# Half of the final sums of an expert layer on TensorE instead of GpSimd

## The chip, the cores and the metric

The kernel runs on one core of one Trainium2 chip. The metric is device time of one execution in microseconds (us), lower is better. Before the change three runs took 312.62, 312.9 and 315.28 us, median 312.9.

## What is computed

A small vision tower over 128 images in fp32: patch embedding (shift, convolution, layer norm, dense), 8-head attention, a layer norm, then a routed expert layer with 16 experts over 2048 tokens of 128 numbers, and a last layer norm.

```
h = tok(x)
h = layernorm(h + attn(h))
out = 0
for e in range(16):
    g = silu(xf @ W1[e]) * (xf @ W3[e])
    out = out + tw[:, e:e+1] * (g @ W2[e])
h = layernorm(h + out)          # eps 1e-5, over the 128 numbers of a token
```

## The kernel before

Everything is written out by hand for each engine, with semaphores. SyncE (`sp`) and ScalarE (`ac`) issue the plain DMAs, GpSimd (`pool`) the indirect ones. After attention, the tokens are scattered into a list per expert, and a loop over tiles of 128 list entries runs the experts; in unrolled bodies of eight steps TensorE does the up and down products, ScalarE the silu, VectorE the gating and weighting, and GpSimd adds the 128 result rows of each tile to `sums_even` or `sums_odd` in HBM by a scatter with addition (L499, L500), even steps to the one, odd steps to the other. `sums_even` also holds the residual.

The final stage is what the change touches. `acc` is a view of the SBUF tensor `wall`, `acc[:, a, t, :]`, with a = 0 for the even and 1 for the odd sums, and t = 0 to 15 the tile of 128 tokens. The tiles are taken in four quarters h of four tiles. In order:

- SyncE waits for the last even scatter and loads four quarters of `sums_even` (3, 0, 1, 2), waits for the last odd scatter and loads quarters 3 and 1 of `sums_odd` (L408); ScalarE loads quarters 0 and 2 of `sums_odd` (L718). Each quarter has a semaphore `sums_in[h]`.
- GpSimd adds odd to even for quarter 3, then quarter 2 (L520, raising `summed[1]`, `summed[0]`); VectorE does so for quarters 0 and 1 (L1080).
- ScalarE waits for `summed[1]` and takes mean and variance of quarter 3's four tiles (L724, L728, L731). VectorE takes bn_stats of tiles 0 to 7 (L1084), waits for `summed[0]`, takes those of tiles 8 to 11 (L1087), and aggregates (L1090).
- VectorE waits for ScalarE's variances, adds eps (L1093, called the scale step below), makes the inverse root with three Newton rounds (L777 to L785) and the shift (L1097).
- VectorE and ScalarE rescale the sixteen tiles by the tables `LAST_DVE` and `LAST_ACT`, one group of tiles per quarter (L1101, L737), and SyncE issues one output DMA per quarter when both engines' groups are done (L419).

TensorE has nothing to do in the final stage: its program ends with the down product of the last expert step (L1423). `keep_clock(n)`, used between attention and the experts, issues n matmuls of 384 columns, ident by `wqkv`, into bank 0 and nobody reads them. Banks 0 to 3 hold the up products, 5 and 6 the down products, 7 the transposed input; bank 4 isn't used by the expert loop.

Of the kernel before, what the change touches and what calls it, by code (L numbers as in the profile page):

```python
# [13 lines left out]
ALU = mybir.AluOpType  # L14
ACT = mybir.ActivationFunctionType
# [6 lines left out]
D = 128  # L22
# [24 lines left out]
MAXT = P  # L47
EARLY_STEPS = 8
EARLY = EARLY_STEPS + 2
LAST_DVE = ((0, 1, 2), (4, 5), (8, 9, 10), (12, 13))  # L50
LAST_ACT = ((3,), (6, 7), (11,), (14, 15))
FIRST_SCATTERS = 16
EARLY_QUARTERS = 2
POOL_QUARTERS = 2
# [12 lines left out]
def build_program(nc, xmain, xrim, taps, wrim, conv_b, gamma, beta, dense_w, dense_b, wqkv_t,  # L67
# [4 lines left out]
    with ctx:  # L72
        def sb(name, shape, dt=F32):
            return ctx.enter_context(nc.sbuf_tensor(name, shape, dt))

        def sem(name):
            return ctx.enter_context(nc.semaphore(name))

        bank = [ctx.enter_context(nc.psum_tensor(f"bank{i}", [P, 512], F32)) for i in range(8)]
# [11 lines left out]
        ident = sb("ident", [P, P])  # L91
# [15 lines left out]
        wqkv = sb("wqkv", [P, 3 * D])  # L107
# [5 lines left out]
        st6b = sb("st6b", [P, TILES, 6])  # L113
        mvb = sb("mvb", [P, TILES, 2])
        rstdb = sb("rstdb", [P, TILES])
        shift = sb("shift", [P, TILES])
# [84 lines left out]
        act = kvflat[:, 1536:1536 + 2 * HID].rearrange("p (s t) -> p s t", s=2)  # L201
# [4 lines left out]
        acc = wall[:, 0:2 * TILES * D].rearrange("p (a t d) -> p a t d", a=2, t=TILES)  # L206
# [69 lines left out]
        sums_in = [sem(f"sums_in{h}") for h in range(4)]  # L276
        summed = [sem("summed0"), sem("summed1")]
        fin_act = sem("fin_act")
# [9 lines left out]
        fin_ok = sem("fin_ok")  # L288
# [4 lines left out]
        def wait_blocks(eng, q):  # L293
# [4 lines left out]
            else:  # L298
                eng.wait_ge(kv_in, 64 * POOL_QUARTERS + 128 * (q + 1 - POOL_QUARTERS))
                eng.wait_ge(kv_pool, 64 * POOL_QUARTERS)  # L300

        block = ctx.enter_context(nc.Block())

        @block.sync
        def _(sp):
# [108 lines left out]
            sp.wait_ge(added[1], rest * (8 * U) + (8 * U + 32))  # L414
            load_sums(1, (3, 1))
            for h in range(4):
                sp.wait_ge(fin_ok, h + 1)
                sp.wait_ge(fin_act, h + 1)
                sp.dma_start(out[:, 4 * h:4 * h + 4, :], acc[:, 0, 4 * h:4 * h + 4, :]).then_inc(out_done, 16)  # L419
            sp.wait_ge(out_done, 64)  # L420

# [1 line left out]
        def _(pool):  # L423
# [68 lines left out]
            def add_results(j, u):  # L492

                s = u % 2
                pool.wait_ge(yw_ok, j * U + (u + 3))
                pool.wait_ge(added[s], j * (8 * U) + (u // 2 * 16 + 32))

                pool.wait_ge(carried, j * U + (u + 1))
                pool.tensor_tensor(waited[:, s:s + 1], mark[:, :], mark[:, :], ALU.add).then_inc(carried, 1)  # L499
                pool.indirect_dma_start(  # L500
                    out=sums[s], out_offset=bass.IndirectOffsetOnAxis(ap=ids[:, u:u + 1].bitcast(U32), axis=0),
                    in_=yw[:, u, :], in_offset=None, bounds_check=TOKENS + P - 1,
                    compute_op=ALU.add).then_inc(added[s], 16)
# [10 lines left out]
                    add_results(j, u)  # L514
            for u in range(U):
                add_results(rest, u)

            for h in (3, 2):
                pool.wait_ge(sums_in[h], 32)
                pool.tensor_tensor(acc[:, 0, 4 * h:4 * h + 4, :], acc[:, 0, 4 * h:4 * h + 4, :],  # L520
                                   acc[:, 1, 4 * h:4 * h + 4, :], ALU.add).then_inc(summed[h - 2], 1)

        @block.scalar
        def _(ac):
# [196 lines left out]

            ac.wait_ge(summed[1], 1)
            for t in range(4):
                last = ac.activation(act[:, 0, t * D:(t + 1) * D], acc[:, 0, 12 + t, :], ACT.Copy, scale=1 / D,  # L724
                                     accum_out=mvb[:, 12 + t, 0:1])
            last.then_inc(mean_ok, 1)
            ac.wait_ge(mean_ok, 1)
            ac.activation(minus_mean[:, :], mvb[:, 12:16, 0], ACT.Copy, scale=-(D ** -0.5)).then_inc(mean_ok, 1)  # L728
            ac.wait_ge(mean_ok, 2)
            for t in range(4):  # L730
                last = ac.activation(act[:, 1, t * D:(t + 1) * D], acc[:, 0, 12 + t, :], ACT.Square,  # L731
                                     bias=minus_mean[:, t:t + 1], scale=D ** -0.5, accum_out=mvb[:, 12 + t, 1:2])
            last.then_inc(var_act, 1)
            ac.wait_ge(shift_ok, 1)
            for tiles in LAST_ACT:
                for t in tiles:
                    last = ac.activation(acc[:, 0, t, :], acc[:, 0, t, :], ACT.Identity, bias=shift[:, t:t + 1],  # L737
                                         scale=rstdb[:, t:t + 1])
                last.then_inc(fin_act, 1)

        @block.vector
        def _(dve):
            c = [0]

            def step(inst):

                inst.then_inc(dve_s, 1)
                c[0] += 1

            def settled():  # L750
                dve.wait_ge(dve_s, c[0])
# [237 lines left out]
            for t in range(TPQ):  # L989
                last = nc.vector.tensor_scalar(x1[:, (NQ - 1) * TPQ + t, :], ATT[:, t * P:(t + 1) * P], mvb[:, t, 0:1],  # L990
                                               rstdb[:, t:t + 1], ALU.subtract, ALU.mult)
# [89 lines left out]
                                             acc[:, 1, 4 * h:4 * h + 4, :], ALU.add))  # L1081
            settled()
            for t in range(8):
                step(nc.vector.bn_stats(st6b[:, t, :], acc[:, 0, t, :]))  # L1084
            dve.wait_ge(summed[0], 1)
            for t in range(8, 12):
                step(nc.vector.bn_stats(st6b[:, t, :], acc[:, 0, t, :]))  # L1087
            settled()
            for t in range(12):
                step(nc.vector.bn_aggr(mvb[:, t, :], st6b[:, t, :]))  # L1090
# [7 lines left out]
                                           in1=rstdb[:, :], op0=ALU.mult, op1=ALU.mult).then_inc(shift_ok, 1)  # L1098
            for tiles in LAST_DVE:
                for t in tiles:  # L1100
                    last = nc.vector.tensor_scalar(acc[:, 0, t, :], acc[:, 0, t, :], mvb[:, t, 0:1],  # L1101
                                                   rstdb[:, t:t + 1], ALU.subtract, ALU.mult)
                last.then_inc(fin_ok, 1)

        @block.tensor
        def _(pe):
            T = nc.tensor
# [48 lines left out]
            tile = lambda a: (lambda t: a[:, t * P:(t + 1) * P])  # L1156


            def keep_clock(n):


                for _ in range(n):
                    T.matmul(bank[0][:, 0:3 * D], ident[:, :], wqkv[:, :], start=True, stop=True)  # L1163

            def norm_back(q):
                pe.wait_ge(yn_ok, q + 1)
# [217 lines left out]
            value_fills(3, range(6, 8))  # L1384
            x1_turned(2)
            keep_clock(1)
            probs_back(3)
            router(2)
# [4 lines left out]
            context_back(3)  # L1393
            attention_out(3)
            keep_clock(6)
            x1_turned(NQ - 1)
            keep_clock(2)
            router(NQ - 1)
            table_rows(1)
# [4 lines left out]
            def x_transpose(i, s, loads):  # L1404
                pe.wait_ge(xtile_in[s], loads)
                T.transpose(bank[7][:, 0:P], xin[:, s, :], ident[:, :]).then_inc(xt_ps, 1)  # L1406

            def expert(i, experts):
                return pe.value_load(experts[0:1, bass.ds(i, 1)], min_val=0, max_val=E - 1)

            def up(i, s):

                pe.wait_ge(xt_ok, i + 1)
                pe.wait_ge(wc_ok, i + 1)
                for c8 in range(2 * HC):
                    last = T.matmul(bank[2 * s + c8 // HC][:, c8 % HC * P:(c8 % HC + 1) * P],  # L1416
                                    wcur[:, s, c8 * P:(c8 + 1) * P], xT[:, s, :], start=True, stop=True)
                last.then_inc(up_ps, 1)

            def down(i, s, e):  # L1420
                pe.wait_ge(gu_ok, i + 1)
                for c4 in range(HC):
                    last = T.matmul(bank[5 + s][:, 0:D], guT[:, s, c4, :],  # L1423
                                    wall[:, bass.ds(e * WEXP + 2 * HID + c4 * D, D)],
                                    start=(c4 == 0), stop=(c4 == HC - 1))
                last.then_inc(y_ps, 1)
# [9 lines left out]
            def steps(j, experts, last=False):  # L1436


                for u in range(U):
                    s = u % 2  # L1440
                    i = j * U + u
                    e_down = expert(i, experts)
                    if not last or u + 1 < U:
                        up(i + 1, 1 - s)
                    if not last or u + 2 < U:
                        x_transpose(i + 2, s, j * (16 * U) + (64 + 32 * (u // 2)))
                    pe.wait_ge(yw_ok, i + 1)
                    down(i, s, e_down)
# [5 lines left out]
            with pe.Fori(EARLY_STEPS // U, rest) as j:  # L1454
                steps(j, expert_row)
            steps(rest, expert_row, last=True)


def host_layout(x, conv_w):
# [60 lines left out]
```

## Time and profile before

| | |
|---|---|
| median of three runs | 312.9 us |
| profiled execution, its own time | 313.32 us |
| its span | 311.6 us |
| TensorE matmul busy | 257.7 us (83%) |
| VectorE busy | 147.1 us (47%) |
| GpSimd busy | 155.5 us (50%) |
| ScalarE busy | 126.5 us (41%) |
| mean granted TensorE clock | 0.91 |

The span is the time between the first and the last instruction of the profiled execution, the rest of its time lies around it. Busy shares are averages over stages with different limits: TensorE's 83% says nothing of the last 27 us, in which it does nothing. The granted clock is a share of 2.4 GHz and takes two levels, 1.00 and 0.50; a mean between them is a mix. A matmul on fp32 data shows in the trace as two MATMUL records. The profile's line numbers are those of the kernel before; the change shifts them by a few.

### The profile page before, as it was taken

Reading aid. Unit: us, or ns where it says so; the run is one execution under the profiler, and the core shown is the slowest. Engines: PE = TensorE matmul, PEld = TensorE weight load, DVE = VectorE, ACT = ScalarE, POOL = GpSimd, SP = SyncE. Lnnn points to the kernel's source line nnn. Section 1 sums busy time; section 2 is a strip of 40 time slices with the busy share of each in tenths; the row PEclk is TensorE's granted clock in tenths of the full one; section 3 lists DMA queues with packets and bytes.
Section 4 is the critical chain, followed back from the end, with each engine's and each line's share of the span. In section 5 each row is a group of like instructions: output and inputs, shape, how many; then the busy total and the mean of one; then the engine's idle time right before and its main releaser. Section 6 shows DMA issues by size and latency. Waiting matters only on the chain.

```text
span 311.6 us, 7260 instructions
## 1 busy us (share of the span) xinstructions
PE 257.7 (83%) x2211; PEld 226.4 (73%) x2212; DVE 147.1 (47%) x552; ACT 126.5 (41%) x220; POOL 155.5 (50%) x182
## 2 busy tenths in 40 slices
PE   7588998997999697999878978899999999994000
PEld 7576786896779554876557968799999999994000
DVE  3212050063744365269995433345555555553085
ACT  1003247138124712640325545255665656650043
POOL 8400201530017731776777778786665666657030
PEclk9979999997799958797999999799999999998555
DMA  7989686850059705960133534355334433432813
GB/s 275 307 256 328 171 297 266 255 147 0 2 81 315 282 5 83 396 231 15 44 80 90 117 73 56 47 62 61 48 46 54 54 49 49 50 48 25 231 47 135
DMA packets 35134, 40.32 MB, mean 129 GB/s; under 512 B 10565, under 2 KB 29284, under 8 KB 34722
## 3 DMA queue, kind: packets, MB, share of 16 engines
q1 hardware_dynamic: 23728, 32.80, 34.4%
q0 software_dynamic: 8640, 5.63, 13.1%
q10 hardware_dynamic: 2738, 1.54, 1.8%
q8 instruction: 15, 0.25, 0.3%
q14 instruction: 13, 0.11, 0.1%
HBM read 27.99 MB, written 12.40 MB: 130 GB/s over the span
## 4 chain that ended last, share of the span: by engine, by line
PE 56%; DMA 16%; DVE 11%; ACT 7%; issue 3%; SPq 2%; ACTq 1%; POOL 1%; DVEq 0%; POOLq 0%
PE bank L1416 19%; PE bank L1423 8%; PE bank L1128 7%; DMA wqkv<-in_wqkv_t 6%; PE bank L1239 5%; DMA sums_odd<-kvblk,ids 4%; PE bank L1257 3%; ACT vblk L607 3%; DMA vblk<-lists 3%; PE bank L1227 2%; PE bank L1201 2%; PE bank L1153 2%; DMA wall<-sums_odd 2%; PE bank L1198 2%; PE bank L1406 1%
## 5 line engine op out<-in xcount | busy, mean ns | idle before, releaser
L476 POOL DMA_INDIRECT lists<-rows,idx x64 | 63.0, 985 | 55.6 <-DVE idx L915 37.1
L1416 PE MATMUL bank<-kvblk 128*128 128x128 f32 x640 | 79.9, 279 | 1.6 <-ACT kvblk L686 0.7
L1416 PEld LDWEIGHTS bank<-kvblk 128*128 128x128 f32 x640 | 76.0, 195 | 3.3 <-issue 2.4
L681 ACT ACTIVATE kvblk<-bank 128x512 f32<-128x512 f32 x40 | 23.9, 597 | 54.3 <-PE bank L1416 52.7
L686 ACT ACTIVATE kvblk<-wall 128x1024 f32 x40 | 42.2, 1057 | 6.8 <-issue 2.8
L1423 PE MATMUL bank<-wall,kvblk 128*128 x320 | 42.9, 277 | 0.7 <-DVE kvblk L1013 0.7
L1423 PEld LDWEIGHTS bank<-wall,kvblk 128*128 128x128 f32 x320 | 38.9, 192 | 1.3 <-issue 1.1
L500 POOL DMA_INDIRECT sums_even<-kvblk,ids x20 | 31.3, 1563 | 10.7 <-POOL waited L499 7.0
L500 POOL DMA_INDIRECT sums_odd<-kvblk,ids x20 | 31.5, 1573 | 8.8 <-issue 8.1
L1128 PE MATMUL bank<-wconv,wall 128*128 128x128 f32 (+2 forms) x256 | 32.5, 285 | 3.6 <-DMA wall<-in_xrim 3.6
L1128 PEld LDWEIGHTS bank<-wconv,wall 128*128 128x128 f32 (+2 forms) x256 | 31.3, 201 | 5.5 <-issue 5.5
L1013 DVE TENSOR_TENSOR kvblk<-kvblk,bank 128x512 f32<-128x512 f32 x40 | 27.5, 687 | 8.7 <-ACT kvblk L681 8.6
L1009 DVE COPY kvblk<-bank 128x128 f32<-128x128 f32 x40 | 11.7, 292 | 37.3 <-PE bank L1406 37.3
L607 ACT ACTIVATE vblk<-bank 128x512 f32<-128x512 f32 x32 | 19.1, 604 | 20.9 <-PE bank L1239 20.8
L1239 PEld LDWEIGHTS bank<-ident,kvblk 128*128 128x128 f32 x128 | 21.1, 248 | 6.7 <-ACT vblk L607 2.9
L1239 PE MATMUL bank<-ident,kvblk 128*128 128x128 f32 x128 | 23.9, 336 | 2.3 <-DMA kvblk<-kvT 1.6
L460 POOL DMA_DIRECT2D kvblk<-kvT x8 | 4.1, 524 | 40.3 <-issue 23.6
L769 DVE BATCH_NORM_STATS2 st6b<-bank 128x6 f32<-128x128 f32 x32 | 7.1, 285 | 32.5 <-PE bank L1128 31.6
L1068 DVE TENSOR_SCALAR kvblk<-bank,vblk 128x128 f32<-128x128 f32 x40 | 14.0, 351 | 6.1 <-DVE ids L1065 5.2
L499 POOL TENSOR_TENSOR waited<-mark 1x1 f32<-1x1 f32 x40 | 9.4, 235 | 13.8 <-DVE kvblk L1068 12.6
L1406 PE MATMUL bank<-ident,kvblk 128*128 128x128 f32 x40 | 11.1, 278 | 3.4 <-DMA vblk<-lists 3.4
L1163 PE MATMUL bank<-wqkv,ident 128*128 128x384 f32 x36 | 13.8, 527 | 0.0
(202 smaller groups left out, 308.1 us busy)
## 6 DMA issues: line engine op xcount, KB each, us to landing
wall<-in_wexp SPq DMA_DIRECT2D x16, 768.0 KB
wall<-in_xmain SPq DMA_DIRECT2D x3, 1536.0 KB, 6.7
kvblk<-lists SPq DMA_DIRECT2D x40, 64.0 KB
wall<-in_taps SPq DMA_DIRECT2D x2, 960.0 KB, 7.1
wall<-in_xmain SPq DMA_DIRECT2D x2, 768.0 KB, 9.0
wall<-in_xrim SPq DMA_DIRECT2D x4, 384.0 KB, 10.1
kvblk<-kvT SPq DMA_DIRECT2D x24, 64.0 KB
sums_odd<-filler SPq DMA_DIRECT2D x1, 1088.0 KB, 9.9
```

What stands on the lines that cost most here:

```text
L476: pool.indirect_dma_start(out=lists, out_offset=bass.IndirectOffsetOnAxis(ap=idx[:, q, n:n + 1].bitcast(U32), axis=0), in_=rows[:, q * TPQ ...
L500: pool.indirect_dma_start(out=sums[s], out_offset=bass.IndirectOffsetOnAxis(ap=ids[:, u:u + 1].bitcast(U32), axis=0), in_=yw[:, u, :], in_ ...
L607: ac.activation(vblk[:, 4 * f:4 * f + 4, :], VT[f % 2][:, :].rearrange("p (i d) -> p i d", d=D), ACT.Copy).then_inc(vt_act, 1)
L681: ac.activation(act[:, s, :], bank[2 * s][:, :], ACT.Silu).then_inc(act_ok, 1)
L686: ac.activation(wcur[:, s, :], wall[:, bass.ds(e * WEXP, 2 * HID)], ACT.Copy).then_inc(wc_ok, 1)
L1013: nc.vector.tensor_tensor(guT[:, s, :, :].rearrange("p c t -> p (c t)"), act[:, s, :], bank[2 * s + 1][:, :], ALU.mult).then_inc(gu_ok, 1)
L1068: nc.vector.tensor_scalar(yw[:, u, :], bank[5 + s][:, 0:D], meta[:, bass.ds((j * U + u) * META + e, 1)], float(G ** -0.5), ALU.mult, ALU.m ...
L1128: last = T.matmul(CONV[q][:, t * D:(t + 1) * D], xcol[0:k, s, ch, t * P:(t + 1) * P], wconv[0:k, ch, :], start=(ch == 0 and t == 0), stop= ...
L1239: last = T.transpose(VT[f % 2][:, (i % 4) * D:(i % 4 + 1) * D], kvblk[:, :, 0, i], ident[:, :])
L1406: T.transpose(bank[7][:, 0:P], xin[:, s, :], ident[:, :]).then_inc(xt_ps, 1)
L1416: last = T.matmul(bank[2 * s + c8 // HC][:, c8 % HC * P:(c8 % HC + 1) * P], wcur[:, s, c8 * P:(c8 + 1) * P], xT[:, s, :], start=True, stop ...
L1423: last = T.matmul(bank[5 + s][:, 0:D], guT[:, s, c4, :], wall[:, bass.ds(e * WEXP + 2 * HID + c4 * D, D)], start=(c4 == 0), stop=(c4 == HC ...
```

## The change

GpSimd's two adds go. TensorE gets, behind its last expert step, 30 calls of the filler matmul into bank 4, and then for quarter 3 and quarter 2 two matmuls each with the identity, which sum even and odd into bank 1 and bank 0. A function `total(t)` names where tile t's sum lies: SBUF for tiles 0 to 7, the banks for 8 to 15. The statistics and the rescaling read there. In the rescaling, tile 11 goes to VectorE and tiles 12, 13 to ScalarE, so that each bank is read by one engine only; SyncE's waits for the outputs follow.

```diff
-LAST_DVE = ((0, 1, 2), (4, 5), (8, 9, 10), (12, 13))
-LAST_ACT = ((3,), (6, 7), (11,), (14, 15))
+LAST_DVE = ((0, 1, 2), (4, 5), (8, 9, 10, 11))
+LAST_ACT = ((3,), (6, 7), (12, 13, 14, 15))
...
+        def total(t):
+            return acc[:, 0, t, :] if t < 8 else bank[t // 4 - 2][:, t % 4 * D:(t % 4 + 1) * D]
...
             for h in range(4):
-                sp.wait_ge(fin_ok, h + 1)
-                sp.wait_ge(fin_act, h + 1)
+                if h < 3:
+                    sp.wait_ge(fin_ok, h + 1)
+                if h != 2:
+                    sp.wait_ge(fin_act, min(h + 1, 3))
                 sp.dma_start(out[:, 4 * h:4 * h + 4, :], acc[:, 0, 4 * h:4 * h + 4, :]).then_inc(out_done, 16)
...
-            for h in (3, 2):
-                pool.wait_ge(sums_in[h], 32)
-                pool.tensor_tensor(acc[:, 0, 4 * h:4 * h + 4, :], acc[:, 0, 4 * h:4 * h + 4, :],
-                                   acc[:, 1, 4 * h:4 * h + 4, :], ALU.add).then_inc(summed[h - 2], 1)
...
             for tiles in LAST_ACT:
                 for t in tiles:
-                    last = ac.activation(acc[:, 0, t, :], acc[:, 0, t, :], ACT.Identity, bias=shift[:, t:t + 1],
+                    last = ac.activation(acc[:, 0, t, :], total(t), ACT.Identity, bias=shift[:, t:t + 1],
...
             for tiles in LAST_DVE:
                 for t in tiles:
-                    last = nc.vector.tensor_scalar(acc[:, 0, t, :], acc[:, 0, t, :], mvb[:, t, 0:1],
+                    last = nc.vector.tensor_scalar(acc[:, 0, t, :], total(t), mvb[:, t, 0:1],
...
-            def keep_clock(n):
+            def keep_clock(n, b=0):
                 for _ in range(n):
-                    T.matmul(bank[0][:, 0:3 * D], ident[:, :], wqkv[:, :], start=True, stop=True)
+                    T.matmul(bank[b][:, 0:3 * D], ident[:, :], wqkv[:, :], start=True, stop=True)
...
             steps(rest, expert_row, last=True)
+            keep_clock(30, 4)
+            for h in (3, 2):
+                pe.wait_ge(sums_in[h], 32)
+                for a in range(2):
+                    last = T.matmul(bank[h - 2][:, :], ident[:, :],
+                                    acc[:, a, 4 * h:4 * h + 4, :].rearrange("p t d -> p (t d)"),
+                                    start=(a == 0), stop=(a == 1))
+                last.then_inc(summed[h - 2], 1)
```

At the end of TensorE's program, the last down product of the expert loop is followed by the program's end. Before:

```order
L1423 ISA [waits gu_ok,yw_ok]
L1423 MATMUL bank<-wall,kvblk 128x128
L1423 ISA
L1423 MATMUL bank<-wall,kvblk 128x128
L72 UNCONDITIONAL_BRANCH
```

And of the change, the same place:

```order
L1424 MATMUL bank<-wall,kvblk 128x128
L1164 MATMUL bank<-wqkv,ident 128x384 x30
L1462 MATMUL bank<-wall,ident 128x512 [waits sums_in3]
L1462 MATMUL bank<-wall,ident 128x512
L1462 MATMUL bank<-wall,ident 128x512 [waits sums_in2]
L1462 MATMUL bank<-wall,ident 128x512
L72 UNCONDITIONAL_BRANCH
```

The 30 fillers (L1164) carry no wait; the four matmuls of the sums stand behind them.

VectorE waits for one of the two sums in the middle of its statistics. The end of its program before:

```order
L1080 TENSOR_TENSOR wall<-wall 128x512 [waits sums_in0]
L1080 TENSOR_TENSOR wall<-wall 128x512 [waits sums_in1]
L1084 BN_STATS st6b<-wall 128x6 [waits dve_s]
L1084 BN_STATS st6b<-wall 128x6 x7
L1087 BN_STATS st6b<-wall 128x6 [waits summed0]
L1087 BN_STATS st6b<-wall 128x6 x3
L1090 BN_AGGR mvb<-st6b 128x2 [waits dve_s]
L1090 BN_AGGR mvb<-st6b 128x2 x11
L1093 TENSOR_SCALAR veps<-mvb 128x16 [waits var_act,dve_s]
```

Of the change, from the same place on:

```order
L1081 TENSOR_TENSOR wall<-wall 128x512 [waits sums_in0]
L1081 TENSOR_TENSOR wall<-wall 128x512 [waits sums_in1]
L1085 BN_STATS st6b<-wall 128x6 [waits dve_s]
L1085 BN_STATS st6b<-wall 128x6 x7
L1088 BN_STATS st6b<-bank 128x6 [waits summed0]
L1088 BN_STATS st6b<-bank 128x6 x3
L1091 BN_AGGR mvb<-st6b 128x2 [waits dve_s]
L1091 BN_AGGR mvb<-st6b 128x2 x11
L1094 TENSOR_SCALAR veps<-mvb 128x16 [waits var_act,dve_s]
```

The order is the same; the wait for `summed[0]` at the ninth bn_stats is now one for TensorE, and that bn_stats and its three followers read a bank.

## Rows read from the trace of the kernel before

**Rows 1.** Chain that ended last, tail: start us, us, what.

```profile
296.93 3.36 DVE wall L1080 x2
300.31 1.64 DVE st6b L1084 x8
...
306.44 2.31 DVE wall L1101 x9
```

**Rows 2.** Waits, 284 to 312 us: who waited for whom; us, times, longest.

```profile
ACT kvblk L724 <- POOL wall L520: 15.4, 1, 15.4
```

**Rows 3.** Timeline: start us, us, engine, line, operation, out<-in, count [idle before].

```profile
283.68 1.15 PE L1423 MATMUL bank<-wall,kvblk 128*128 x8 [0.72 <-DVE kvblk L1013]
...
296.80 2.92 POOL L520 TENSOR_TENSOR wall<-wall 128x512 f32<-128x512 f32 x2 [8.09 <-DMA wall<-sums_odd]
...
298.09 0.31 ACT L724 ACTIVATE kvblk<-wall 128x128 f32<-128x128 f32 x1 [15.39 <-POOL wall L520]
...
301.10 0.19 ACT L731 ACTIVATION_READ_ACCUMULATOR kvblk<-wall,minus_mean 128x1 f32 x1
301.87 0.85 DVE L1087 BATCH_NORM_STATS2 st6b<-wall 128x6 f32<-128x128 f32 x4
...
303.70 0.17 DVE L1093 TENSOR_SCALAR veps<-mvb 128x16 f32<-128x16 f32 x1
...
306.21 2.42 ACT L737 ACTIVATE wall<-wall,shift,rstdb 128x128 f32<-128x128 f32 x6 [4.92 <-DVE shift L1097]
```

**Rows 4.** Groups by form: ... xcount | busy us, mean ns | idle before.

```profile
L1080 DVE TENSOR_TENSOR wall<-wall 128x512 f32<-128x512 f32 x2 | 3.3, 1712 | 11.3 <-DMA wall<-sums_odd 11.3
L1013 DVE TENSOR_TENSOR kvblk<-kvblk,bank 128x512 f32<-128x512 f32 x40 | 27.5, 687 | 8.7 <-ACT kvblk L681 8.6
L1101 DVE TENSOR_SCALAR wall<-wall,mvb,rstdb 128x128 f32<-128x128 f32 x10 | 2.6, 342 | 0.0
L990 DVE TENSOR_SCALAR rows<-bank,mvb,rstdb 128x128 f32<-128x128 f32 x4 | 1.4, 403 | 0.0
L558 ACT ACTIVATE yn<-bank,shift,rstdb 128x128 f32<-128x128 f32 x16 | 6.0, 467 | 7.4 <-DVE shift L802 7.4
L737 ACT ACTIVATE wall<-wall,shift,rstdb 128x128 f32<-128x128 f32 x6 | 2.4, 480 | 4.9 <-DVE shift L1097 4.9
```

**Rows 5.** Line L1163, whole span: duration ns min/median/max; then idle us, times.

```profile
L1163 PE MATMUL bank<-wqkv,ident x36: 486/486/847, 133.4 to 160.6; 128*128 128x384 f32 x36
...
  issue: 1.4, 5
```

**Rows 6.** Timeline, TensorE, 157.5 to 161 us; then L1163 there, first and last start.

```profile
157.70 3.42 PE L1163 MATMUL bank<-wqkv,ident 128*128 128x384 f32 x10
160.97 0.27 PE L1406 MATMUL bank<-ident,kvblk 128*128 128x128 f32 x1
...
L1163 PE MATMUL bank<-wqkv,ident x10: 486/486/522, 157.7 to 160.6; 128*128 128x384 f32 x10
```

**Rows 7.** Stretches: us, PE, PEld, DVE, ACT, POOL busy (x), clock, DMA share, GB/s.

```profile
163.00:281.00 118.00, 112.42 (x970) 109.95 (x969) 58.55 (x172) 63.45 (x77) 81.61 (x94) 0.99 0.42 60
...
286.00:287.00 1.00, 0.00 (x0) 0.00 (x0) 0.00 (x0) 0.00 (x0) 0.90 (x2) 0.50 0.00 0
```

**Rows 8.** Timeline, TensorE, two 512-wide records and the next matmul.

```profile
116.68 1.04 PE L1206 MATMUL bank<-yT,wf 128*128 128x512 f32 x2
117.56 0.61 PE L1179 MATMUL bank<-dwg,yT 128*128 128x128 f32 x4
```

**Rows 9.** Timeline of the third output's issue; then the stretch 308.5 to 310.5.

```profile
308.26 0.33 SPq L419 DMA_DIRECT2D out<-wall  x1
...
308.50:310.50 2.00, 0.00 (x0) 0.00 (x0) 0.24 (x1) 0.13 (x1) 0.00 (x0) 0.50 1.04 386
```

**Rows 10.** Stretches during six filler calls; columns as in rows 7.

```profile
145.00:146.00 1.00, 1.00 (x3) 0.60 (x2) 0.97 (x8) 0.00 (x0) 0.38 (x1) 0.50 0.00 0
146.00:147.00 1.00, 1.00 (x4) 0.57 (x3) 0.85 (x5) 0.00 (x0) 0.70 (x2) 0.98 0.00 0
```

More of the change, by code:

```diff
@@ L723, in _ @@
             for t in range(4):
-                last = ac.activation(act[:, 0, t * D:(t + 1) * D], acc[:, 0, 12 + t, :], ACT.Copy, scale=1 / D,
+                last = ac.activation(act[:, 0, t * D:(t + 1) * D], total(12 + t), ACT.Copy, scale=1 / D,
                                      accum_out=mvb[:, 12 + t, 0:1])
@@ L730, in _ @@
             for t in range(4):
-                last = ac.activation(act[:, 1, t * D:(t + 1) * D], acc[:, 0, 12 + t, :], ACT.Square,
+                last = ac.activation(act[:, 1, t * D:(t + 1) * D], total(12 + t), ACT.Square,
                                      bias=minus_mean[:, t:t + 1], scale=D ** -0.5, accum_out=mvb[:, 12 + t, 1:2])
@@ L1083, in _ @@
             for t in range(8):
-                step(nc.vector.bn_stats(st6b[:, t, :], acc[:, 0, t, :]))
+                step(nc.vector.bn_stats(st6b[:, t, :], total(t)))
             dve.wait_ge(summed[0], 1)
             for t in range(8, 12):
-                step(nc.vector.bn_stats(st6b[:, t, :], acc[:, 0, t, :]))
+                step(nc.vector.bn_stats(st6b[:, t, :], total(t)))
             settled()
```

## The prediction

> **What bounds the kernel now.** I read the chain of work that ended last first, because the change touches only the final stage. In the tail it is one line without branches [rows 1]: the sums come back from HBM by 296.9 us, VectorE adds quarters 0 and 1 until 296.93 + 3.36 = 300.29, takes statistics (12 bn_stats, 12 bn_aggr), goes through ten dependent [128, 16] operations for the inverse root, and rescales until 306.44 + 2.31 = 308.75; output transfers close the span at 311.6. The reader should see that nothing but VectorE, and the transfers before and after it, stands there.
>
> The list of waits of the same stretch names what else hangs on GpSimd [rows 2]: ScalarE waits for its sum of quarter 3. In the timeline [rows 3] GpSimd's two sums run from 296.80 to 299.72, ScalarE's statistics from 298.09 to 301.10 + 0.19 = 301.29, VectorE's reach the scale step (L1093) at 303.70. ScalarE therefore has 303.70 - 301.29 = 2.4 us to spare, and GpSimd's second sum (299.72) is ready well before VectorE comes to it, at 300.31 + 1.64 = 301.95 [rows 1]. The first lesson: GpSimd is not on the path by its own result. It can be there only through VectorE's two adds, which took 1712 ns each while GpSimd added too, where the same 128x512 shape with one PSUM operand takes 687 [rows 4].
>
> **Removed.** Two GpSimd adds (2.92 us). VectorE's two adds lose their neighbour; bounds for one are 0.69 us, the row with a PSUM operand, and the 1.71 us of now. I take 0.69, as nothing else then runs on GpSimd; unless the sums come early the choice changes nothing, as will be seen. So the adds end about 296.93 + 1.4 = 298.3, 2 us earlier than now, and the eight statistics of quarters 0 and 1 (1.64 us) at 300.0. These 2 us are what the change could give; what follows decides whether they are ever seen.
>
> **Added on TensorE.** In program order behind the last expert matmul: 30 filler calls 384 columns wide, then four 512-wide calls that make the two sums. TensorE works in order and the fillers wait for nothing, so the sums start at the later of two times: the landing, 296.9, and the end of the fillers.
>
> The end of the fillers: an fp32 call leaves two MATMUL records (the kernel's keep_clock calls until here are 1+6+2+4+4+1 = 18, and the page has 36 such records), so 30 calls are 60 records [rows 5]. Their spacing at the full clock comes from an uninterrupted run of ten, from 157.70 until the next matmul begins at 160.97 [rows 6]: 3.27/10 = 0.327 us; start to start inside the run it is (160.6 - 157.7)/9 = 0.322 [rows 6]. The median *duration* of such a record, 486 ns [rows 5], overlaps its neighbours and must not be multiplied. I take 0.324: 60 x 0.324 = 19.4 us (bounds 19.3 and 19.6). The last eight expert matmuls start at 283.68 and last 1.15 us in all, each 0.275 long; the next may start about 284.67 [rows 3]. So the fillers stream until 284.67 + 19.4 = **304.1 us**, 7.2 us past the landing.
>
> Their clock: TensorE enters at granted clock 1.00, and it falls to 0.50 only at 286.0, a microsecond after its last work; from 163 to 281 it was busy 95% of the time with the clock at 0.99 [rows 7]. Fillers without gaps are as busy, so I leave them at the full clock.
>
> The sums: two calls are four records 512 wide. At the full clock two such start (117.56 - 116.68)/2 = 0.44 apart, 0.59 long (1.04 - 0.44 = 0.60) [rows 8]. Bank 1 (quarter 3) is complete at 304.1 + 3 x 0.44 + 0.59 = 306.0, bank 0 (quarter 2) at 304.1 + 7 x 0.44 + 0.59 = 307.8. Upper bound for a record: the 0.88 us spacing that doubling gives at half clock, +1.8 and +3.5 us; I take the full clock, as there is no pause between the fillers and the sums.
>
> **What waits for it.** ScalarE's statistics, queued alone behind the wait for quarter 3, take 301.29 - 298.09 = 3.2 us, from a bank as from SBUF (a 128x128 Identity is 467 against 480 ns [rows 4]): 306.05 + 3.2 = 309.25. VectorE waits for bank 0 before its last four bn_stats; behind them in its queue are the aggregations, the scale step, the root and the rescaling, everything. 307.85 + 0.85 (four bn_stats, as now) + 0.98 (aggregation, from their end at 301.87 + 0.85 = 302.72 to the scale step at 303.70) gives the scale step at 309.7, after ScalarE's 309.25, against 303.70 now [rows 3]: **+6.0 us**. The 2 us that the quicker adds gave only lengthen VectorE's wait.
>
> **The new deal of the last tiles.** ScalarE rescales seven tiles instead of six, one step of (2.42 - 0.48)/5 = 0.39 us [rows 3]: it ends 0.27 us later than VectorE did. VectorE has nine instead of ten, four out of PSUM at 403 instead of 342 ns [rows 4]: no net change. Quarter 2's output can be issued only with tile 11, VectorE's last, some 0.5 us later than now (308.26 [rows 9] to 308.75), and quarter 3's behind it on SyncE, a third of a microsecond later. The four outputs already move nearly end to end, at 386 GB/s with all engines busy from 308.5 to 310.5 [rows 9], so a later issue is partly covered by the queue: I take +0.2, bounds 0 and +0.45.
>
> **Sum.** +6.0 + 0.2 = +6.2 us. The profiled execution, span 311.6, counts 313.32 us, hence 319.5; on the median of 312.9 it is **319.1 us**. The run of 315.28 shows that single executions lie apart by more than most of my terms. SyncE's loads, GpSimd's scatters and all loops are unchanged.
>
> **Rivals.** (1) *The fillers are out of the way in time* (not slower). With a record every (296.9 - 284.67)/60 = 0.204 us or less they end before the landing. The sums start at 296.9, bank 0 is ready at 296.9 + 3.67 = 300.6, the scale step comes at 302.5, 1.2 us earlier, less 0.2 for the deal: 312.9 - 1.0 = 311.9 us, within 1%. The point at which it decides is a filler end at 304.1 - 6.2 = 297.9 us, a spacing of 0.22 us. For it: that the work on TensorE would be small beside the 12.2 us in which it is otherwise idle there, with a shorter record. Against: no 384-wide record runs that densely; 0.322 to 0.327 is what the trace has. The Trainium skill ("TensorE: Matmul & The Clock Gate", section "Back-to-back issue gap") gives N/2.4 + 2.5 ns for one warm matmul, 162.5 ns for 384 columns; by it the 60 records would take 9.75 us and this rival would hold. The trace does not agree: 324 ns, about twice that, for each fp32 record. Chance 0.04.
>
> (2) *The fillers run, or come to run, at half clock.* Six such calls from 143.6 on began at a clock of 0.50 [rows 10], and half the clock is twice the spacing: 60 x 0.648 = 38.9 us, so they end at 323.6, and with sums at 0.88 a record the scale step is at about 333: some +29 us, 342. A part of it only gives values between. Against: the stretch at 143 us entered already slow, and recovered while the fillers ran (0.98 from 146 on). Chance 0.03.
>
> (3) *Same mechanism, other size*: a delay under 3 us, if most of the fillers overlap something I do not see, 0.03, around 314.5; or over 8.5 us, if TensorE's longer straight code is delivered late, 0.03. The nearest row for a late delivery is 1.4 us of "issue" idle over 36 filler records [rows 5], 2.3 us over 60, and these idle times stood at weight loads, beside the matmuls.
>
> **How the numbers follow.** The forecast has 0.87, its own terms giving 318.6 to 320.3. The range 317.5 to 321.5 adds the run-to-run spread and the late-delivery price and leaves out rivals 1, 2 and most of 3. One per cent, 3.1 us, is about what a measurement of this kernel can tell from none: slower 0.93 (forecast, rival 2, the upper half of 3), same 0.05, faster 0.02.
>
> **What would show it.** Right, if TensorE shows 60 records from about 284.7 to 304 at clock 1.00; if the sums' records start within a few tens of ns of the last filler, not at the landing; if VectorE's adds are about 0.7 us each and the engine then waits about 7.8 us for bank 0; if ScalarE starts near 306.0. Wrong, if TensorE is idle, waiting for the transfer, before the sums; if the clock falls among the fillers; if VectorE's scale step waits last for ScalarE.

## The result

The changed kernel takes 319.89 us in the median of four runs (318.53, 319.54, 320.24, 320.76), against 312.76 us before (312.62 to 315.28, four runs): a ratio of 1.0189, 95% interval [1.0122, 1.0255]. It is slower by about 2%; whether by more or less than 2% the interval leaves open. Here and below, medians take in every execution, while ratios and their intervals are estimated from the fast ones, those within 1.5% of the fastest of the same kernel, so a ratio is not the quotient of two medians. The forecast was 319.1 us in a range of 317.5 to 321.5.

| | before | after |
|---|---|---|
| profiled execution, its own time | 313.32 us | 320.76 us |
| span | 311.6 us | 319.0 us |
| TensorE matmul busy | 257.7 us | 281.8 us |
| VectorE busy | 147.1 us | 145.0 us |
| GpSimd busy | 155.5 us | 151.9 us |
| mean granted TensorE clock | 0.91 | 0.934 |

The page of the changed kernel: busy time of two engines, then the span in 40 slices, of which the last three or four are the final stage.

```profile
PE 281.8 (88%) x2279; PEld 240.9 (76%) x2280; DVE 145.0 (45%) x551; ACT 126.6 (40%) x221; POOL 151.9 (48%) x180
...
PE   8678998988999697988879977999999999989970
...
PEclk9999999995899667897999999899999999999995
```

TensorE is now busy to the last slice but one, with the clock up. Both are what one usually wants, and the kernel is slower: busy time rose by 24.1 us, of which only the 3.6 us of the sums are work that anybody needs.

The timeline of the final stage of the changed kernel (start us, us, engine, line, operation, count, idle before and what ended it):

```profile
284.92 1.15 PE L1424 MATMUL bank<-wall,kvblk 128*128 x8 [0.72 <-DVE kvblk L1014]
...
285.91 19.52 PE L1164 MATMUL bank<-wqkv,ident 128*128 128x384 f32 x60
...
292.64 0.80 SPq L412 DMA_DIRECT2D wall<-sums_odd  x2
...
298.53 0.69 DVE L1081 TENSOR_TENSOR wall<-wall 128x512 f32<-128x512 f32 x1 [11.64 <-DMA wall<-sums_odd]
299.62 0.69 DVE L1081 TENSOR_TENSOR wall<-wall 128x512 f32<-128x512 f32 x1 [0.40 <-DMA wall<-sums_odd]
300.35 1.64 DVE L1085 BATCH_NORM_STATS2 st6b<-wall 128x6 f32<-128x128 f32 x8
...
305.26 3.60 PE L1462 MATMUL bank<-wall,ident 128*128 128x512 f32 x8
...
307.18 0.28 ACT L725 ACTIVATE kvblk<-bank 128x128 f32<-128x128 f32 x1 [23.24 <-PE bank L1462]
...
308.89 0.89 DVE L1088 BATCH_NORM_STATS2 st6b<-bank 128x6 f32<-128x128 f32 x4 [6.91 <-PE bank L1462]
...
310.76 0.17 DVE L1094 TENSOR_SCALAR veps<-mvb 128x16 f32<-128x16 f32 x1
```

These answer to [rows 3]. The sixty filler records occupy TensorE from 285.91 without a gap, and the first record of the sums starts at 305.26, although the last landing that anything waited for released VectorE at 299.62, and from 300 on the DMA share is 0.00. VectorE has its eight statistics done at 301.99 and then waits 6.91 us for bank 0.

The chain of work that ended last, which before ran through VectorE's adds [rows 1], now runs through the fillers:

```profile
286.07 19.35 PE bank L1164 x60
305.43 3.45 PE bank L1462 x8
308.87 0.02 issue
308.89 0.90 DVE st6b L1088 x4
```

**How the traces are compared.** The work ahead of the final stage moves the total by microseconds from one execution to the next: over ten traces the last eight expert matmuls start between 282.15 and 290.34 us. I call their start T0 and read the tail from it. From T0 to the scale step the kernel before takes 303.70 - 283.68 = 20.02 us, the changed one 310.76 - 284.92 = 25.84; from there to the end of the span 7.90 and 8.24. The tail is longer by 5.82 + 0.34 = 6.2 us, the sum of the forecast; the other 1.2 us of the two spans' difference of 7.4 lie ahead of T0, where no instruction was changed.

Two traces of the unchanged kernel differ by 0.39 us at the scale step (below), so a few tenths there tell nothing. And one thing stays open. In the five traces with the sums on TensorE T0 lies at 284.12 to 290.34 us, in the five without at 282.15 to 283.68. That may be chance, as every kernel but the one before has a single trace; nothing here shows whether the change also delays the work ahead of T0.

### The profile page after: what moved, and what is told of

It reads as the page before. It is cut to its first block, busy times and chain, and to the rows that moved or that the text cites. A ratio compares the mean times of both kernels' runs of the same rounds, so it can differ in the third digit from the quotient of the medians.

```text
span 319.0 us, 7392 instructions
## 1 busy us (share of the span) xinstructions
PE 281.8 (88%) x2279; PEld 240.9 (76%) x2280; DVE 145.0 (45%) x551; ACT 126.6 (40%) x221; POOL 151.9 (48%) x180
## 4 chain that ended last, share of the span: by engine, by line
PE 65%; DVE 9%; DMA 9%; ACT 7%; SPq 5%; issue 3%; ACTq 1%
PE bank L1417 19%; PE bank L1424 9%; PE bank L1129 7%; PE bank L1164 6%; DMA wqkv<-in_wqkv_t 6%; PE bank L1240 5%; PE bank L1258 3%; ACT vblk L608 3%; PE bank L1154 2%; PE bank L1228 2%; PE bank L1202 2%; DMA vblk<-lists 2%; PE bank L1199 2%; PE bank L1286 1%; SPq L348 1%
## 5 line engine op out<-in xcount | busy, mean ns | idle before, releaser
L1129 PE MATMUL bank<-wconv,wall 128*128 128x128 f32 (+2 forms) x256 | 31.5, 279 | 2.6 <-DMA wall<-in_xrim 2.6
L1129 PEld LDWEIGHTS bank<-wconv,wall 128*128 128x128 f32 (+2 forms) x256 | 30.4, 195 | 4.5 <-issue 4.5
L1164 PE MATMUL bank<-wqkv,ident 128*128 128x384 f32 x96 | 33.3, 502 | 0.0
L1164 PEld LDWEIGHTS bank<-wqkv,ident 128*128 128x128 f32 x96 | 18.5, 198 | 12.0 <-issue 1.4
L1240 PE MATMUL bank<-ident,kvblk 128*128 128x128 f32 x128 | 23.9, 336 | 2.3 <-DMA kvblk<-kvT 1.6
```

The source lines that it names most:

```text
L1129: last = T.matmul(CONV[q][:, t * D:(t + 1) * D], xcol[0:k, s, ch, t * P:(t + 1) * P], wconv[0:k, ch, :], start=(ch == 0 and t == 0), stop= ...
L1164: T.matmul(bank[b][:, 0:3 * D], ident[:, :], wqkv[:, :], start=True, stop=True)
L1240: last = T.transpose(VT[f % 2][:, (i % 4) * D:(i % 4 + 1) * D], kvblk[:, :, 0, i], ident[:, :])
```

## The experiments

Theory A: the sums start when the fillers end. Rivals: the way through TensorE and the banks is dear by itself (B), or the fillers slow the transfers and the other engines (C). All numbers are us of the profiled execution, from T0 to the start of the scale step, from there to the end of the span, and their sum, the tail; "before" is [rows 3].

| kernel | T0 to scale step | scale step to the span's end | tail |
|---|---|---|---|
| before | 20.02 | 7.90 | 27.92 |
| before, again | 20.41 | 7.84 | 28.25 |
| changed, 30 fillers | 25.84 | 8.24 | 34.08 |
| changed, 24 | 21.97 | 8.28 | 30.25 |
| changed, 18 | 18.85 | 8.21 | 27.06 |
| changed, 0 | 20.95 | 8.21 | 29.16 |
| before + 30 fillers | 19.92 | 7.85 | 27.77 |
| before, adds apart | 20.02 | 7.89 | 27.91 |
| before, new deal only | 19.87 | 7.97 | 27.84 |
| even halves first | 18.48 | 8.30 | 26.78 |

**24 fillers.**

```diff
-            keep_clock(30, 4)
+            keep_clock(24, 4)
```

> The changed kernel with 24 filler calls. A: the fillers end at 284.7 + 15.5 = 300.2, the sums start there, the scale step is 6 x 0.645 = 3.9 us earlier than with 30, time 315.4 to 316.0. B: as with 30, about 319. C: between.

Measured: 317.35 us in the median of four runs, ratio 1.0132, interval [1.0023, 1.0241]. The time is above A's 315.4 to 316.0. As ratios to 312.9, A's times are about 1.009 and B's 319 is 1.0195, and the interval holds both: the times don't decide. The trace does:

```profile
286.45 1.15 PE L1424 MATMUL bank<-wall,kvblk 128*128 x8 [0.72 <-DVE kvblk L1014]
...
302.93 3.60 PE L1462 MATMUL bank<-wall,ident 128*128 128x512 f32 x8
...
306.56 0.89 DVE L1088 BATCH_NORM_STATS2 st6b<-bank 128x6 f32<-128x128 f32 x4 [2.84 <-PE bank L1462]
...
308.42 0.17 DVE L1094 TENSOR_SCALAR veps<-mvb 128x16 f32<-128x16 f32 x1
```

The scale step came 25.84 - 21.97 = 3.87 us earlier in the tail; six calls at 0.645 us make 3.87. The slope is A's, and B, which has none, is excluded.

**18 fillers.**

```diff
-            keep_clock(30, 4)
+            keep_clock(18, 4)
```

> The changed kernel with 18 filler calls in place of 30. Theory A (the sums start when the fillers end): 36 records of 0.3225 us end at 284.7 + 11.6 = 296.3, before the landing at 296.9, so the sums start with the transfer, TensorE is idle for a few tenths before them, and the time is 312.0 +- 0.7. Rival B (the two sums through TensorE and the banks are dear by themselves, whatever stands before them): the time stays at 317 or more. Rival C (a good part of the loss is the later landing that the changed kernel's trace shows, 299.6 against 296.9): 314 to 315.

Measured: 313.57 us, ratio 1.0019 [0.9966, 1.0072]. The loss is gone, and B's 317 (a ratio of 1.013) is outside the interval; A's 312.0 (0.997) and C's 314 to 315 (1.004 to 1.007) are both inside. Its profiled execution was a long one, 319.17 us, but with T0 at 290.34 its excess lies ahead of the tail, and only the tail is read:

```profile
290.34 1.15 PE L1424 MATMUL bank<-wall,kvblk 128*128 x8 [0.72 <-DVE kvblk L1014]
291.33 11.78 PE L1164 MATMUL bank<-wqkv,ident 128*128 128x384 f32 x36
...
303.59 3.70 PE L1462 MATMUL bank<-wall,ident 128*128 128x512 f32 x8 [0.48 <-DMA wall<-sums_odd]
303.93 0.69 DVE L1081 TENSOR_TENSOR wall<-wall 128x512 f32<-128x512 f32 x1 [11.62 <-DMA wall<-sums_odd]
304.84 0.69 DVE L1081 TENSOR_TENSOR wall<-wall 128x512 f32<-128x512 f32 x1 [0.21 <-DMA wall<-sums_odd]
305.57 1.65 DVE L1085 BATCH_NORM_STATS2 st6b<-wall 128x6 f32<-128x128 f32 x8
...
307.33 0.89 DVE L1088 BATCH_NORM_STATS2 st6b<-bank 128x6 f32<-128x128 f32 x4
...
309.19 0.17 DVE L1094 TENSOR_SCALAR veps<-mvb 128x16 f32<-128x16 f32 x1
```

TensorE is idle for 0.48 us before the sums and released by the transfer. VectorE has its own eight statistics done at 307.22 and bank 0 is complete at 307.29, so the two arrive nearly together. The scale step is 1.17 us earlier than in the first trace of before, and 1.56 earlier than in the second. B is out: twelve calls less are worth 25.84 - 18.85 = 7.0 us. C as the cause of the loss goes by the landings. VectorE's second add, which waits for quarter 1, starts 14.70, 14.90 and 14.50 us after T0 with 30, 24 and 18 fillers, and 14.80 with none (next run): the fillers don't move it. The gain left, 27.92 - 27.06 = 0.9 us of the tail, is below what the timing tells.

**No fillers.**

```diff
-            keep_clock(30, 4)
+            keep_clock(0, 4)
```

> The changed kernel without fillers. The sums start at the landing with TensorE's clock down since about 286. A, with a clock that counts: eight records 0.86 apart, bank 0 at 296.9 + 7.1 = 304.0, scale step at 305.9, time 315.0 +- 0.7. If the clock did not matter for the sums: 311.9. B: 317 or more.

Measured: 314.26 us, ratio 1.0050 [1.0000, 1.0100]. As a ratio to 312.9, A's 315.0 is 1.007, inside the interval; the 311.9 of a clock that doesn't matter is 0.997 and B's 317 is 1.013, both outside. The timeline has the price of a lowered clock:

```profile
284.94 1.15 PE L1424 MATMUL bank<-wall,kvblk 128*128 x8 [0.72 <-DVE kvblk L1014]
...
298.44 5.55 PE L1462 MATMUL bank<-wall,ident 128*128 128x512 f32 x8 [12.35 <-DMA wall<-sums_odd]
...
299.74 0.69 DVE L1081 TENSOR_TENSOR wall<-wall 128x512 f32<-128x512 f32 x1 [0.34 <-DMA wall<-sums_odd]
...
304.02 0.89 DVE L1088 BATCH_NORM_STATS2 st6b<-bank 128x6 f32<-128x128 f32 x4 [1.92 <-PE bank L1462]
...
305.89 0.17 DVE L1094 TENSOR_SCALAR veps<-mvb 128x16 f32<-128x16 f32 x1
```

Eight records take 5.55 us instead of 3.60, the first ones 0.85 apart and the last ones 0.43, as the clock comes back among them. The clock matters, then, by 1.95 us of TensorE and 1.92 us of VectorE's waiting, and the scale step comes 20.95 - 18.85 = 2.1 us later than with 18 fillers: the fillers serve a purpose, and none at all is the lesser mistake. I had priced all eight at half clock, 1.5 us too much for bank 0.

**The fillers alone, in the kernel before.**

```diff
             steps(rest, expert_row, last=True)
+            keep_clock(30, 4)
```

`keep_clock` also gets its second argument, the bank, as in the change.

> The kernel before, GpSimd's adds kept, with only the 30 filler calls added at the end of TensorE's program; nothing waits for them. A: no change, 312.8 +- 0.6 (they end near 304, before the outputs). Rival C (19 us of matmuls slow the scatters, the loads or the other engines): 314 or more, and a landing after 298.

Measured: 314.1 us, ratio 1.0050 [1.0008, 1.0092], while the tail is 27.77 us against 27.92. The 19.5 us of matmuls that delay the changed kernel by 6 us don't do so where nobody waits behind them. But both signs of C are there: the time is above A's 312.8 +- 0.6, the ratio's interval leaves 1 out, and the last landing is after 298.

Here VectorE's first add also came before GpSimd's:

```profile
296.35 0.69 DVE L1080 TENSOR_TENSOR wall<-wall 128x512 f32<-128x512 f32 x1 [11.55 <-DMA wall<-sums_odd]
297.49 2.96 POOL L520 TENSOR_TENSOR wall<-wall 128x512 f32<-128x512 f32 x2 [9.72 <-DMA wall<-sums_odd]
298.63 0.69 DVE L1080 TENSOR_TENSOR wall<-wall 128x512 f32<-128x512 f32 x1 [1.58 <-DMA wall<-sums_odd]
```

Both VectorE adds took 0.69 us, not the 1.71 of [rows 4], and GpSimd's second one 1.73 instead of 1.57: which engine begins decides which waits. The last landing released VectorE's second add 298.63 - 282.83 = 15.80 us after T0, a microsecond later than in the changed kernel, and SyncE's odd loads took 8.2 us from issue to landing (median), 6.2 in the first trace of before. The quicker adds made up for it, so the equal tails don't show that the fillers cost nothing. In the changed kernel no such delay appears with fillers. Whether they cost half a per cent here stays open; the 6 us they don't explain.

**The kernel before, once more.**

> The kernel before, unchanged, for its trace. From the start of the last eight expert matmuls to the scale step the first trace has 303.70 - 283.68 = 20.0 us. Theory A (that stretch is the same in every execution but for the transfers, and what moves the total is the work ahead of it): 20.0 +- 0.6, whatever the total. Theory of the port (VectorE's adds take 1.7 us each whenever GpSimd's add has begun first): 1.7 if GpSimd starts first, 0.7 if VectorE does.

```profile
295.65 1.25 POOL L520 TENSOR_TENSOR wall<-wall 128x512 f32<-128x512 f32 x1 [8.57 <-DMA wall<-sums_odd]
295.79 3.34 DVE L1080 TENSOR_TENSOR wall<-wall 128x512 f32<-128x512 f32 x2 [11.66 <-DMA wall<-sums_odd]
```

One run, 312.21 us; 20.41 us to the scale step, within the 0.6 allowed, and GpSimd first by 0.14 us, with VectorE's adds at 1.71 us. The stretch from VectorE's first add to the scale step is 6.77 us, as in the first trace. So the tail repeats to some tenths, and those come from the landing.

**The adds apart.** GpSimd waits until VectorE's two adds are done; nothing on TensorE. VectorE's adds raise the new semaphore `dve_added`, and VectorE itself waits for both by it.

```diff
+            pool.wait_ge(dve_added, 2)
             for h in (3, 2):
                 pool.wait_ge(sums_in[h], 32)
```

> The kernel before, with GpSimd's two adds held back until VectorE's two adds are done; nothing on TensorE. VectorE's adds should take 0.69 us each. Theory 1 (the adds side by side cost the kernel before up to 2 us): VectorE adds end near 298.4, GpSimd's quarter 2 near 301.2, the scale step comes 0.7 us earlier in the tail (19.3 us from the last expert matmuls, not 20.0). Rival (holding GpSimd back costs as much as it gives): 20.0 or more. Time 312.0 to 313.0, not to be told from before.

Measured: 312.57 us, ratio 1.0007 [0.9968, 1.0046]; scale step at 20.02 us, not at 19.3.

```profile
297.53 0.69 DVE L1082 TENSOR_TENSOR wall<-wall 128x512 f32<-128x512 f32 x1 [0.43 <-DMA wall<-sums_odd]
...
298.31 2.49 POOL L522 TENSOR_TENSOR wall<-wall 128x512 f32<-128x512 f32 x2 [10.39 <-DVE wall L1082]
...
300.83 0.87 DVE L1089 BATCH_NORM_STATS2 st6b<-wall 128x6 f32<-128x128 f32 x4 [0.93 <-POOL wall L522]
...
302.91 0.17 DVE L1095 TENSOR_SCALAR veps<-mvb 128x16 f32<-128x16 f32 x1 [0.27 <-ACT kvblk L733]
```

My number was wrong. The adds do take 0.69 us each, but 0.43 us of the gain goes into waiting for quarter 1 to land, 0.93 into waiting for GpSimd, 0.27 for ScalarE. From VectorE's first add to the scale step it is 302.91 - 296.42 = 6.49 us against 6.77: 0.3 us, and the first add, which starts 13.53 us after T0 here and 13.25 in [rows 3], hides that. The 0.3 is the net of two things, since holding GpSimd back makes its sums later. Where its adds are gone altogether, with 18 fillers, the same stretch is 309.19 - 303.93 = 5.26 us: the 2 us of busy time were worth 1.5 of the path there.

**The new deal alone.** In the kernel before, only the tables and SyncE's waits of the change.

> The kernel before with only the new deal of the last tiles and SyncE's waits. From the scale step to the end of the span the kernel before has 7.9 us, the changed one 8.2. If the deal itself is the cause: 8.2 here. If the reads from the banks are: 7.9.

One run, 312.4 us. From the scale step to the end it is 7.97 us, near the 7.9 of before and not 8.2. The other four traces with the old deal have 7.84 to 7.90, the five of the changed kernel's kind 8.21 to 8.30, so the differences are clear of the spread. VectorE's nine tiles end after 2.39 us here; in the changed kernel, with four read from a bank at 404 ns each, after 315.79 - 313.15 = 2.64. The deal costs about 0.1 us, the reads from the bank about 0.25.

**Even halves first.** TensorE sums the even halves as they land, and only the odd ones after the last landing; `even_in` are two new semaphores, which SyncE's even loads of quarters 2 and 3 raise in place of `sums_in`; the arguments of the matmuls are as before.

```diff
-                                 ).then_inc(sums_in[h], 16)
+                                 ).then_inc(even_in[h - 2] if a == 0 and h > 1 else sums_in[h], 16)
...
-            keep_clock(30, 4)
-            for h in (3, 2):
-                pe.wait_ge(sums_in[h], 32)
-                for a in range(2):
+            keep_clock(14, 4)
+            for a in range(2):
+                for h in (3, 2):
+                    pe.wait_ge((even_in[h - 2], sums_in[h])[a], 16)
                     last = T.matmul(bank[h - 2][:, :], ident[:, :],
                                     acc[:, a, 4 * h:4 * h + 4, :].rearrange("p t d -> p (t d)"),
                                     start=(a == 0), stop=(a == 1))
-                last.then_inc(summed[h - 2], 1)
+                    if a:
+                        last.then_inc(summed[h - 2], 1)
+                if not a:
+                    keep_clock(2, 4)
```

> The changed kernel with 14 fillers, then the even halves of quarters 3 and 2 summed as they land, two more fillers, and the odd halves after the last landing. TensorE then needs two records for a quarter after the landing, not four: bank 1 is ready 0.86 us and bank 0 1.7 us sooner than with 18 fillers. Theory: VectorE is then bound by its own adds and statistics, so the scale step moves by 0.1 us at most against 18 fillers: 18.6 to 18.9 us after the last expert matmuls. Rival (bank 0 is still what VectorE waits for): 18.2 or less. Time 311.5 to 313, about the 18 fillers.

Measured: 311.74 us, ratio 0.9981 [0.9935, 1.0027]; the scale step at 18.48 us, the earliest of all kernels.

```profile
297.18 1.12 PE L1463 MATMUL bank<-wall,ident 128*128 128x512 f32 x2
297.54 0.69 DVE L1082 TENSOR_TENSOR wall<-wall 128x512 f32<-128x512 f32 x1 [11.45 <-DMA wall<-sums_odd]
...
298.67 1.13 PE L1463 MATMUL bank<-wall,ident 128*128 128x512 f32 x2 [0.36 <-DMA wall<-sums_odd]
...
299.19 1.64 DVE L1086 BATCH_NORM_STATS2 st6b<-wall 128x6 f32<-128x128 f32 x8
...
300.75 0.87 DVE L1089 BATCH_NORM_STATS2 st6b<-bank 128x6 f32<-128x128 f32 x4
```

Bank 0 is complete at 299.80, a microsecond before VectorE comes to it: the mechanism of the theory holds, the number is 0.1 us below its range. From VectorE's first add the scale step takes 5.06 us, 5.26 with 18 fillers and 6.77 before. The tail is 1.1 us shorter than before, 0.4% of the kernel, and the timing cannot confirm so little. It is the best version found; that it beats the kernel before isn't shown by the times.

## Why the prediction was right

The times and the trace bear out the mechanism of the forecast, with some of its terms a little off.

- *Sixty records at 0.324 us*: from the start of the fillers to that of the sums it is 305.26 - 285.91 = 19.35 us, 0.3225 each; the forecast had 19.4. The ten records of [rows 6] were enough to foresee sixty. A filler call costs two such spacings. The Trainium skill ("TensorE: Matmul & The Clock Gate", section "Back-to-back issue gap") has N/2.4 + 2.5 ns for one warm matmul; with that for each record the fillers would have ended before the landing. The measured spacing of these fp32 records, 322.5 ns, is about twice that, and it decides.
- *The clock stays up*: granted clock 1.00 from 285 to 308.
- *Sums at 0.44 per record*: (3.60 - 0.59)/7 = 0.43. ScalarE was forecast to start 3 x 0.44 + 0.59 = 1.91 us after the sums begin and started at 307.18 - 305.26 = 1.92.
- *VectorE's adds at 0.69 us*: 692 ns each. The forecast of their end, 1.4 us after the first, was short by 0.4 us, because the faster adds overtake the landing of quarter 1; VectorE's wait was therefore 6.9 us and not 7.8. It changed nothing, since it only shortens a wait.
- *ScalarE's statistics at 3.2 us*: from a bank they took 2.9, from 307.18 to 310.10; they end before VectorE's either way.
- *Scale step +6.0 us*: 25.84 - 20.02 = +5.82, and +5.43 against the second trace of before.
- *New deal +0.2 us, bounds 0 and 0.45*: +0.34. Mis-sized was the reading of the bank: I had let the four dearer tiles and the one tile less cancel, but the output of quarter 2 waits for VectorE's last tile now, and that comes 0.25 us later than with tiles in SBUF.
- *Rivals*: no filler at half clock; no late code. The first rival was right in its mechanism and wrong in its condition: 18 calls meet it, 30 don't, and its gain of 1.2 us at the scale step came out as 1.17 or 1.56, by the trace of before that one takes. That 1.17 hits 1.2 so closely is luck. What the forecast called "the 2 us that the change could give" was too much: without GpSimd's adds the stretch from VectorE's first add to the scale step shrinks by 1.5 us with 18 fillers and by 1.7 with the even halves first, and the rest goes into the wait for quarter 1 and for bank 0.

The measured median is 0.8 us above the forecast, inside its range. The profiled execution is 1.2 us above its own forecast of 319.5, and its T0 lies 1.2 us later than in the first trace of before; why, stays open.

## What to carry to other kernels

Work put on an idle engine to keep its clock up is in front of whatever is queued behind it: price it as a stretch of time, calls times spacing taken from a dense run of the same call, and end it just before the awaited transfer lands. Here, in the tail, 18 calls were about right; against them none cost 2 us and 30 cost 7. Better fillers are pieces of the real work that are ready early, such as the halves of a sum that have landed already.

An engine's time in a stage says little of what its removal brings. GpSimd's adds lengthened VectorE's by 2 us, yet keeping them apart brought 0.3 us of the path and taking them away 1.5 to 1.7, since the transfer of the next quarter and the sums themselves were next in line.

## What the runs showed of the hardware

- TensorE's clock came back within one group of eight matmul records after 12.4 idle microseconds: granted clock 0.50 until 302, 0.90 in the next microsecond, then 1.00; the records were 0.85 us apart at first, 0.43 at the end. Restarting cold cost 1.95 us in all, less than doubling the whole group would have given.
- VectorE's add of two SBUF operands (128x512) took 0.69 us alone and 1.67 to 1.75 us where an add of GpSimd had begun before it (by 0.13 us at the first of the two). With VectorE first by 0.09 us (298.63 against 298.72) it kept 0.69, and GpSimd's add took 1.73 us instead of 1.25 to 1.57. The Trainium skill ("SBUF — State Buffer", section "Who interferes with whom") states that issue order, not the shape of the operation, decides who blocks; these traces agree.
- TensorE's 60 matmuls of 384 columns beside 2 MB of loads did not lengthen the loads in a way that repeats: SyncE's odd loads took a median of 6.2 us from issue to landing before, 6.2, 6.6 and 6.2 with 30, 24 and 18 fillers in the changed kernel, 6.7 without any, and 8.2 only in the kernel before with fillers. The other traces without fillers or with 16 have 4.9 to 6.6, so this time varies much by itself.
